# A two-layer graph kernel: three dense slices in other places, small operands in PSUM, and head outputs made before the shares

## The chip, the core and the metric

One core of a Trainium2 chip runs the whole program. Its engines are TensorE (PE), VectorE (DVE), ScalarE (ACT), GpSimd (POOL) and SyncE (SP); the last one only issues DMAs here, and POOL only indirect DMAs (gathers and scatters). The metric is the device time of one execution in microseconds.

## The reference, cut to what matters

```python
edge_index = jnp.stack([src, dst])                  # 25,000 edges, sorted by dst; 100,000 nodes of 32 features
h = jnp.maximum(_layernorm(x, axis=-1), 0.0)
x = x + _L0_gnn_ref(h, src, dst, edge_attr_3, edge_attr_10, edge_weight, L0_gnn_W1, L0_gnn_W2)
h = jnp.maximum(_layernorm(x, axis=-1), 0.0)
x = x + _L1_gnn_ref(h, edge_index, L1_gnn_Wq, L1_gnn_Wk, L1_gnn_Wv, L1_gnn_Wout)
```

Layer 0 makes a message per edge (a tensor product whose weights come from a small network on the edge's features) and adds the messages of a run of edges with one destination to it. Layer 1 is attention with four heads: a score per edge and head, a softmax over the edges of a destination, a weighted sum of the senders' values, an output product. The second `_L1` term contains `x + ...`, so the result holds x, its normalized rows and the attention's output. Most nodes have no edge, and for them only the "dense" rows x + relu(layernorm(x)) count.

## The kernel before

The edges lie as 128 partitions x 196 columns; seven columns are a group, and there are 28 groups. The dense rows are 28 slices of 124 x 29 rows. A slice is loaded into `xin` by SP, summed and centred on DVE (`dense_sums`, `dense_centre`), squared on ACT, summed again (`dense_variance`), its deviation taken on ACT, scaled and added on DVE (`dense_scale`, `dense_add`) and stored by SP. The order of all this work is written out by hand for each engine, with semaphores between engines.

**Phase one** (layer 0) is a loop over the groups. POOL gathers source and destination rows of each column (`x_rows`, L631); DVE normalizes them (`row_sums` L1309, `centre`, `normalize`), PE turns them and makes the tensor product, DVE and ACT multiply it (L1364, L769), DVE halves the products (`halve_rest`, L1350), PE sums them, and DVE makes running sums of messages (L1451). `SLICE1` says which slice goes with which group: 21 slices, all groups but g % 4 = 3. Statistics of the slice lie in group g, its scaling and addition in group g + 1.

**The gap.** The running sums are stored to DRAM, the sums that cross from one partition to the next are repaired by a small turn and scan (`cross`), the corrected row is scattered, and the running sums are loaded back (`s_back`). DVE multiplies them by `is_last` (L1573) and makes 32 backward scans with `holds` (L1576), so that each edge has its destination's total. Between them run the first chunks of a search that finds the row index of each sender: `search_steps` on DVE (L1518), two matmuls per column on PE, a sigmoid with an accumulator on ACT (`compare`, L859), `decode` on DVE (L1524 to L1535). There are 14 chunks of 14 columns; five run here, nine in phase two, one for two groups.

**Phase two** is a loop over the groups again. POOL gathers the senders' sums (L657), DVE adds them to x and centres the rows (`source_rows`, L1609 to L1613), ACT squares (L878), DVE sums the squares (L1630), PE turns the destination rows and makes the query (`query`, L1128 and L1130), and DVE multiplies query and sender rows (L1639) and reduces to scores (L1644). DVE waits for the query immediately before the product:

```python
                if g in SLICE2:
                    dense_scale(SLICE2[g])
                v.drain()
                dve.wait_ge(s_q, g + 1)
                v.tensor_tensor(hprod, tens[b][:, 0:GA * P].rearrange("p (t h f) -> p t h f", t=GA, h=HEADS),
```

Seven slices go with groups 1, 5, 9, ..., 25 (`SLICE2`). While the search runs, PE's order for two groups is: turn g + 1, query g, three pairs of the search, turn g + 2, query g + 1, four pairs. Every `tens` tile is two PSUM banks; a query fills 896 of its 1024 columns.

**Phase three.** After scans for the maximum and the sum of each segment, DVE makes the shares of a group (L1723, L1725) and multiplies the sender rows with them for all heads (`weighted`, L1729); PE turns the seven tiles (L1164), ACT copies them, PE multiplies with the folded weight (L1172), DVE scans, adds the rows (L1740 to L1754), and POOL scatters the rows to the output (L666), a column at a time.

## Time and profile before

| | |
|---|---|
| median of 3 runs | 1258.34 us (1252.8 to 1259.0) |
| profiled execution, its own time | 1253.9 us |
| its span | 1252.1 us |
| busy: DVE, POOL, PE, ACT | 963.5, 839.2, 686.6, 645.6 us |
| mean granted clock of PE | 0.68 of full |

The span is the time between the first and the last instruction of the profile; the execution's own time has 1.8 us around it. Busy time is summed over stages with different limits, so each stage is read by itself.

### The profile page before, as it was taken

To read this page: it belongs to the slowest core of one execution; us is meant where nothing else is said; L and a number is where in the kernel's file an instruction comes from. 1 tells how busy PE (TensorE), PEld (TensorE's weight loads), DVE (VectorE), ACT (ScalarE), POOL (GpSimd) and SP (SyncE) were. 2 spreads that over 40 slices of the span, in tenths; PEclk is the share of its full clock that TensorE was granted. 3 is DMA by queue.
4 is the path that set the end of the run, shared out by engine and by line. 5 is a ranking of instruction groups with operands and counts; after the bars stand their busy time and mean duration, and the time that the engine had idled before them with its cause. 6 is when DMAs were issued, how large, how long until landed. Compare 5 with 4: busy or idle time off the path is not lost.

```text
span 1252.1 us, 14590 instructions
## 1 busy us (share of the span) xinstructions
PE 686.6 (55%) x4324; PEld 543.7 (43%) x4324; DVE 963.5 (77%) x1714; ACT 645.6 (52%) x1657; POOL 839.2 (67%) x796
## 2 busy tenths in 40 slices
PE   1357665857666766566663464555440899940000
PEld 0245553746555555455552232333220898940000
DVE  6489999999998999999955888787888899950000
ACT  1367877777777778687753566665511222200000
POOL 6777777767767677764007877777770477777775
PEclk9877787677877687868675567666765555555555
DMA  3312112123121122221134232232110000000000
GB/s 73 80 27 56 43 42 52 31 52 85 32 58 44 34 51 68 45 56 23 50 102 170 70 96 87 64 97 72 39 30 10 5 12 11 11 10 10 10 10 8
DMA packets 40657, 60.31 MB, mean 48 GB/s; under 512 B 17489, under 2 KB 31077, under 8 KB 40324
## 3 DMA queue, kind: packets, MB, share of 16 engines
q1 hardware_dynamic: 12216, 46.86, 11.6%
q0 software_dynamic: 25184, 12.32, 6.2%
q8 instruction: 35, 0.57, 0.2%
q10 hardware_dynamic: 3180, 0.21, 0.2%
q14 instruction: 42, 0.34, 0.1%
HBM read 40.33 MB, written 19.37 MB: 48 GB/s over the span
## 4 chain that ended last, share of the span: by engine, by line
DVE 40%; POOL 18%; DVEq 13%; issue 10%; PE 9%; ACT 6%; DMA 2%; POOLq 0%; SPq 0%; ACTq 0%
POOL out_dram L666 12%; DVE h1d_or_products L1364 6%; POOL x_rows L631 4%; ACT below L859 3%; DVE h1d_or_products L1350 3%; PE sums L1032 3%; DVE halves_or_steps L1357 2%; POOL agg_or_stacks L657 2%; DVEq L1354 2%; DVE xin L1394 2%; DVE dcen L1389 2%; DVEq L1348 2%; DVEq L1323 1%; DVE h1d_or_products L1451 1%; DVE agg_or_stacks L1341 1%
## 5 line engine op out<-in xcount | busy, mean ns | idle before, releaser
L666 POOL DMA_INDIRECT out_dram<-agg_or_stacks,scatter_index x196 | 195.8, 999 | 110.0 <-issue 61.5
L631 POOL DMA_INDIRECT x_rows<-in_x,src_index x196 | 204.5, 1043 | 96.4 <-issue 49.1
L631 POOL DMA_INDIRECT x_rows<-in_x,dst_index x196 | 218.2, 1113 | 59.8 <-issue 58.2
L657 POOL DMA_INDIRECT agg_or_stacks<-run_sums,sum_row_index x196 | 216.6, 1105 | 60.8 <-issue 56.4
L1364 DVE TENSOR_TENSOR h1d_or_products<-tens,hid 128x768 f32<-128x768 f32 x168 | 155.8, 949 | 11.8 <-PE tens L1026 7.8
L1022 PE MATMUL tens<-w_scalar_stacks,stack_turned 96*128 96x384 bf16 x196 | 65.8, 429 | 100.0 <-DVE h1d_or_products L1364 95.6
L1022 PE MATMUL tens<-w_scalar_stacks,agg_or_stacks 96*128 96x384 bf16 x196 | 66.6, 433 | 95.3 <-DVE h1d_or_products L1364 93.9
L1094 PE MATMUL small<-one_column,halves_or_steps 128*128 128x1 f16 x196 | 37.5, 191 | 104.5 <-ACT below L859 63.9
L769 ACT ACTIVATE h1d_or_products<-tens,hid 128x48 f32<-128x48 f32 x448 | 88.5, 345 | 0.0
L1094 PEld LDWEIGHTS small<-one_column,halves_or_steps 128*128 128x128 f16 x196 | 24.0, 122 | 132.3 <-ACT below L859 80.0
L1032 PE MATMUL sums<-h1d_or_products,ident 128*128 128x192 f32 x448 | 78.9, 330 | 0.0
L1032 PEld LDWEIGHTS sums<-h1d_or_products,ident 128*128 128x128 f32 x448 | 72.2, 190 | 0.0
L1032 PE MATMUL sums<-halves_or_steps,ident 128*128 128x144 f32 x448 | 71.0, 319 | 0.0
L1032 PEld LDWEIGHTS sums<-halves_or_steps,ident 128*128 128x128 f32 x448 | 67.0, 220 | 0.0
L1022 PEld LDWEIGHTS tens<-w_scalar_stacks,stack_turned 96*128 96x128 bf16 x196 | 17.9, 114 | 107.3 <-issue 106.4
L1022 PEld LDWEIGHTS tens<-w_scalar_stacks,agg_or_stacks 96*128 96x128 bf16 x196 | 18.6, 118 | 102.3 <-issue 100.6
L859 ACT ACTIVATE below<-sums,bias_of_src 128x196 bf16<-128x196 f32 x112 | 46.3, 421 | 31.3 <-PE sums L1096 31.3
L946 ACT COPY sameT<-same 128x224 f32<-128x224 f32 x28 | 10.6, 378 | 95.2 <-DVE run L1748 94.7
L751 ACT CAST agg_or_stacks<-agg_or_stacks 128x1680 bf16<-128x1680 f32 x28 | 44.6, 1592 | 22.9 <-DVE agg_or_stacks L1337 22.9
L760 ACT COPY agg_or_stacks<-turnA 96x896 bf16<-96x896 bf16 x42 | 37.8, 901 | 35.6 <-PE turnA L1008 35.6
L1164 PE MATMUL tens<-ident,run 128*128 128x128 f32 x196 | 49.1, 428 | 12.7 <-DVE run L1729 12.7
L1008 PE MATMUL turnA<-identb,agg_or_stacks 128*96 128x128 bf16 x490 | 54.9, 273 | 1.9 <-ACT agg_or_stacks L760 1.9
(283 smaller groups left out, 2270.9 us busy)
## 6 DMA issues: line engine op xcount, KB each, us to landing
src_everywhere<-src_by_columns SPq DMA_DIRECT2D x14, 896.0 KB, 5.0
xin<-in_x SPq DMA_DIRECT2D x27, 449.5 KB
out_dram<-xin SPq DMA_DIRECT2D x27, 449.5 KB
x_rows<-in_x,src_index POOLq DMA_INDIRECT x196, 3.3
x_rows<-in_x,dst_index POOLq DMA_INDIRECT x196, 3.0
run<-run_sums SPq DMA_DIRECT2D x1, 3136.0 KB, 10.3
agg_or_stacks<-run_sums,sum_row_index POOLq DMA_INDIRECT x196, 2.8
out_dram<-agg_or_stacks,scatter_index POOLq DMA_INDIRECT x196, 2.1
```

The lines of the kernel that those rows point to most:

```text
L631: nc.gpsimd.indirect_dma_start(xs[:, t, side, :], None, x, bass.IndirectOffsetOnAxis(ap=idx[:, t:t + 1], axis=0)).then_inc(s_gath[g % LEAD ...
L657: nc.gpsimd.indirect_dma_start(aggr[:, t, :], None, rs, bass.IndirectOffsetOnAxis(ap=ridx[:, t:t + 1], axis=0)).then_inc(s_rsg[g % LEAD2], 16)
L666: nc.gpsimd.indirect_dma_start(out, bass.IndirectOffsetOnAxis(ap=sidx[:, t:t + 1], axis=0), aggr[:, t, :], None, bounds_check=N - 1, oob_i ...
L751: nc.scalar.copy(stack[:, :, 0:SLOTS:2, :], spread(hflat, 2, [P, UNITS * GA, 3, VU])).then_inc(s_hi, 1)
L769: last = nc.scalar.activation(prod[:, 2 * TACT:2 * TACT + 2, j, :], bank[:, :, j * OG:(j + 1) * OG], ACT.Copy, scale=hid[:, b, TACT, j:j + 1])
L859: last = nc.scalar.activation(below[:, t % 4], bank[:, j * T:(j + 1) * T], ACT.Sigmoid, bias=of[:, t:t + 1], scale=256.0, accum_out=to[:, ...
L1008: mm = nc.tensor.transpose(bank[:, i * P:(i + 1) * P], stack[:, c * CH + i].rearrange("p s c -> p (s c)"), identb[:])
L1022: nc.tensor.matmul(bank[:, 0:HID * OG], stackT[b][:, UNITS * t + u, :], w_s[:, i].rearrange("c j o -> c (j o)"), start=(i == 0), stop=(i = ...
L1032: mm = nc.tensor.matmul(sums[:, a * OUTS:b * OUTS].rearrange("p (c o) -> p c o", o=OG), ident[:], halves[:, :, j, :], start=(j == 0), stop ...
L1094: nc.tensor.matmul(parts_of[:, tile:tile + 1], of, one_col[:], start=True, stop=True)
L1164: mm = nc.tensor.transpose(tens[b][:, t * P:(t + 1) * P], zbuf[:, b, t, :], ident[:])
L1364: v.tensor_tensor(prod[:, 2 * t:2 * t + 2], tens[(b + t) % 2][:, :].rearrange("p (a c) -> p a c", a=2)[:, :, 0:HID * OG].rearrange("p a (j ...
```

## The change

1. **Slices.** `SLICE1` becomes 19 slices: one ahead of group 0 (index -1), 18 in the groups. Two (`GAP`) go into the gap, one around `cross` and one before and behind the reload's scans. Phase two keeps seven. SP's weight loads are issued after the first dense loads and the first spread of the senders.
2. **PSUM.** `is_last` and `holds` are copied to PSUM for the gap's product and scans. In phase two the slice's sums and reciprocals and the sums of source and destination rows live in the last 128 columns of `tens[b]`. The wait for the query moves from the product to the head of the group.
3. **Phase three.** The linear map is done before the weighting: PE turns the sender rows (two transposes) and makes each head's output (two matmuls with `ubd`, a block-diagonal weight), for two groups already before the crossing of the scores. DVE multiplies the four heads' outputs with the shares (`ybuf`), sums over the heads, and goes on as before. `share` moves to SBUF. A memset of `ubd` is added at the start.

Cut to its core (blank lines left out); `dsum_p`, `drec_p`, `src_sum`, `dst_sum` are passed to the same instructions as before in the place of SBUF rows.

```diff
@@ -71,9 +71,11 @@
     NP = NG // 2
-    SLICE1 = {g: d for d, g in enumerate(g for g in range(NG) if g % 4 != 3)}
-    SLICE2 = {g: len(SLICE1) + d for d, g in enumerate(g for g in range(NG) if g % 4 == 1)}
-    assert len(SLICE1) + len(SLICE2) == ND
+    SLICE1 = {g: d for d, g in enumerate(g for g in range(-1, NG) if g not in (2, 5, 8, 11, 14, 17, 20, 22, 24, 27))}
+    GAP = (len(SLICE1), len(SLICE1) + 1)
...
-        at = 2 * HEADS * GA
+        at = GA * P
+        dsum_p = [part(bank, at, DR, parts=DP) for bank in tens]
+        drec_p = [part(bank, at, DR, parts=DP) for bank in tens]
+        src_sum = [part(bank, at, GA) for bank in tens]
+        dst_sum = [part(bank, at, BW) for bank in tens]
+        is_last_p = part(tens[0], 0, T)
+        holds_p = part(tens[0], T, T)
...
             spread_src(0)
+            sp.wait_ge(s_w2p, 1)
+            for place, which in enumerate((0, 0, 1, 1, 2, 0)):
+                rows = slice(place * VU, (place + 1) * VU)
+                for u in range(2):
+                    sp.dma_start(w_s[rows, u, :, :], w2s_part[u * VU:(u + 1) * VU, which]).then_inc(s_w2, 16)
+                sp.dma_start(w_v[rows, :, :], w2v_part[:, which]).then_inc(s_w2, 16)
...
                 if c == 1:
                     sp.wait_ge(s_fixd, 16)
                     sp.dma_start(run[:, :, :], rs_rows).then_inc(s_back, 16)
+                if c == 2:
+                    store(GAP[0])
+                if c == 3:
+                    load(GAP[0] + 2)
+            store(GAP[1])
...
                     store(SLICE2[g])
+                if g == 0:
+                    load(GAP[1] + 2)
...
+            dense_square(0)
...
+            dense_deviation(0)
...
                 compare(c, range(PAIRS))
+                if c < len(GAP):
+                    dense_square(GAP[c])
+                    dense_deviation(GAP[c])
...
+            def take_sender(g, b):
+                act.wait_ge(s_zT, g + 1)
+                if past(g, 1):
+                    act.wait_ge(s_y, g - 1)
+                nc.scalar.copy(zT[:, b, 0, :], turn[b][:, 0:P])
+                nc.scalar.copy(zT[0:3 * FEAT, b, 1, :], turn[b][0:3 * FEAT, P:2 * P]).then_inc(s_zS, 1)
+            take_sender(0, 0)
+            take_sender(1, 1)
...
+                g = k * 2 + b
+                output_flags(g, b)
+                if fits(g + 4):
+                    take_sender(g + 4, b)
+            take_sender(2, 0)
+            take_sender(3, 1)
...
-            cross(HEADS, 1)
-            cross(HEADS, 2)
+            def turn_sender(g, b):
+                pe.wait_ge(s_bq, g + 1)
                 if past(g, 1):
                     pe.wait_ge(s_zS, g - 1)
+                elif b == 0:
+                    pe.wait_ge(s_hdS, NG)
                 else:
-                    pe.wait_ge(s_qfree, NG)
-                for t in range(GA):
-                    mm = nc.tensor.transpose(tens[b][:, t * P:(t + 1) * P], zbuf[:, b, t, :], ident[:])
-                mm.then_inc(s_zT, 1)
+                    pe.wait_ge(s_cnt, NCHUNK * PAIRS)
+                rows = cols(aggr, g).rearrange("p t f -> p (t f)")
+                nc.tensor.transpose(turn[b][:, 0:P], rows[:, 0:P], ident[:])
+                nc.tensor.transpose(turn[b][0:3 * FEAT, P:2 * P], rows[:, P:], ident[:]).then_inc(s_zT, 1)
             def outputs(g, b):
                 pe.wait_ge(s_zS, g + 1)
                 if past(g, 1):
                     pe.wait_ge(s_yread, g - 1)
-                for t in range(GA):
-                    mm = nc.tensor.matmul(turn[b][:, t * FEAT:(t + 1) * FEAT], zT[:, b, t, :], ust[:],
-                                          start=True, stop=True)
-                mm.then_inc(s_y, 1)
+                else:
+                    pe.wait_ge(s_qfree, NG)
+                nc.tensor.matmul(tens[b][:, 0:4 * P], zT[:, b, 0, :], ubd[:, :, :].rearrange("p t e -> p (t e)"),
+                                 start=True, stop=True)
+                nc.tensor.matmul(tens[b][:, 4 * P:GA * P], zT[0:3 * FEAT, b, 1, :],
+                                 ubd[0:3 * FEAT, 0:3, :].rearrange("p t e -> p (t e)"),
+                                 start=True, stop=True).then_inc(s_y, 1)
             def group3(k, b):
+                if fits(g + 2):
+                    outputs(g + 2, b)
+                if fits(g + 4):
+                    turn_sender(g + 4, b)
+            turn_sender(0, 0)
+            turn_sender(1, 1)
+            outputs(0, 0)
+            outputs(1, 1)
+            turn_sender(2, 0)
+            turn_sender(3, 1)
+            cross(HEADS, 1)
+            cross(HEADS, 2)
...
+            dense_sums(0)
+            v.drain()
+            dense_centre(0)
...
+            dense_variance(0)
...
             def cross(n, done, far):
                 v.drain().then_inc(s_ends, 1)
+                if done == 0:
+                    dense_sums(GAP[0])
+                    v.drain()
+                    dense_centre(GAP[0])
                 dve.wait_ge(s_endT, done + 1)
...
             search_steps(0)
+            v.tensor_copy(is_last_p, is_last[:])
+            v.tensor_copy(holds_p, holds[:])
             v.drain()
             v.tensor_copy(ends[:, 0, :], runT[:, (NG - 1) % 2, :, GA])
...
             v.tensor_scalar(same_far[:], same[:], FAR, -FAR, ALU.mult, ALU.add)
+            dense_variance(GAP[0])
+            dense_scale(GAP[0])
+            dense_add(GAP[0])
+            dense_sums(GAP[1])
+            v.drain()
+            dense_centre(GAP[1])
+            dense_variance(GAP[1])
             dve.wait_ge(s_back, 16)
-            v.tensor_tensor(run[:, :, :], run[:, :, :], spread(is_last[:], 2, [P, T, FEAT]), ALU.mult)
+            v.tensor_tensor(run[:, :, :], run[:, :, :], spread(is_last_p, 2, [P, T, FEAT]), ALU.mult)
             v.drain()
             for f in range(FEAT):
+                v.tensor_tensor_scan(run[:, ::-1, f], holds_p[:, ::-1], run[:, ::-1, f], carry[:, 1, f:f + 1],
...
+            dense_scale(GAP[1])
+            dense_add(GAP[1])
+            def dst_centre(j, total):
...
+            def source_rows(k, b, total):
...
             def group2(k, b, found):
                 g = k * 2 + b
                 if found and b == 0:
                     search_steps(k + C1)
+                dve.wait_ge(s_q, g + 1)
                 if g in SLICE2:
-                    dense_sums(SLICE2[g])
+                    dense_sums(SLICE2[g], dsum_p[b])
                     v.drain()
-                    dense_centre(SLICE2[g])
+                    dense_centre(SLICE2[g], dsum_p[b])
                 if g % NB == 0 and g // NB + 2 < NBLK:
+                    dst_centre(g // NB + 2, dst_sum[b])
...
                 if g in SLICE2:
                     dense_variance(SLICE2[g])
                 if fits(g + 1):
-                    source_rows(k + b, 1 - b)
+                    source_rows(k + b, 1 - b, src_sum[b])
                 if g in SLICE2:
-                    dense_scale(SLICE2[g])
-                v.drain()
-                dve.wait_ge(s_q, g + 1)
+                    dense_scale(SLICE2[g], drec_p[b])
+                v.drain()
                 v.tensor_tensor(hprod, tens[b][:, 0:GA * P].rearrange("p (t h f) -> p t h f", t=GA, h=HEADS),
                                 spread(cols(aggr, g), 2, [P, GA, HEADS, FEAT]), ALU.mult).then_inc(s_qfree, 1)
...
+            def shares(g, b):
                 at = slice(g * GA, (g + 1) * GA)
                 v.reciprocal(share[:, b], seg_b[:, :, at])
                 v.drain()
                 v.tensor_tensor(share[:, b], share[:, b], seg_m[:, :, at], ALU.mult)
...
             def group3(k, b):
                 g = k * 2 + b
-                if fits(g + 2):
-                    weighted(g + 2, b)
-                else:
-                    v.drain()
+                dve.wait_ge(s_y, g + 1)
+                v.tensor_tensor(ybuf, tens[b][:, 0:GA * P].rearrange("p (t h f) -> p t h f", t=GA, h=HEADS),
+                                share[:, b].rearrange("p h t -> p t h")[:, :, :, None]
+                                .to_broadcast([P, GA, HEADS, FEAT]), ALU.mult).then_inc(s_yread, 1)
                 v.tensor_tensor(ysum, cols(h1d, g), spread(cols(rows_scale_p, g), 2, [P, GA, FEAT]), ALU.mult)
                 v.tensor_copy(yrowT[:, :, 0:1], yrunT[:, 1 - b, :, GA:])
-                dve.wait_ge(s_y, g + 1)
-                v.tensor_copy(yrowT[:, :, 1:].rearrange("p f t -> p t f"),
-                              turn[b][:, 0:GA * FEAT].rearrange("p (t f) -> p t f", t=GA)).then_inc(s_yread, 1)
-                v.drain()
+                v.drain()
+                v.tensor_reduce(yrowT[:, :, 1:].rearrange("p f t -> p t f"), ybuf.rearrange("p t h f -> p t f h"),
+                                AX, ALU.add)
                 v.tensor_tensor(ysum, ysum, cols(x1d, g), ALU.add)
+                v.drain()
                 dve.wait_ge(s_yflag, g + 1)
                 v.tensor_tensor_scan(yrunT[:, b].rearrange("p f t -> p (f t)"),
                                      yflagT[:, b].rearrange("p f t -> p (f t)"),
                                      yrowT.rearrange("p f t -> p (f t)"), 0.0, ALU.mult, ALU.add).then_inc(s_yfree, 1)
                 v.tensor_tensor(ytmp, yrowT[:, :, 1:], spread(cols(first_run_p, g), 1, [P, FEAT, GA]), ALU.mult)
                 v.drain()
-                v.tensor_tensor(yfirst, yfirst, ytmp, ALU.add)
                 v.tensor_tensor(cols(aggr, g), yrunT[:, b, :, 1:].rearrange("p f t -> p t f"), ysum,
                                 ALU.add).then_inc(s_orow, 1)
-            weighted(0, 0)
-            weighted(1, 1)
+                v.tensor_tensor(yfirst, yfirst, ytmp, ALU.add)
+                if fits(g + 1):
+                    shares(g + 1, 1 - b)
+                v.drain()
+            shares(0, 0)
+            v.drain()
             group3(0, 0)
             group3(0, 1)
```

## Rows read from the trace of the kernel before

**Rows 1.** The table of windows, two stages: window, its length, busy us (instructions) of each engine, granted PE clock, DMA share, GB/s.

```profile
60.00:647.00 587.00, 391.11 (x2879) 323.17 (x2879) 546.44 (x832) 436.59 (x971) 380.56 (x350) 0.77 0.20 48
...
708.00:945.00 237.00, 121.74 (x550) 67.66 (x548) 194.76 (x323) 127.06 (x440) 177.07 (x170) 0.67 0.23 66
```

**Rows 2.** Groups of POOL by line, whole span: busy us, mean ns; idle before, releasers.

```profile
L657 POOL DMA_INDIRECT agg_or_stacks<-run_sums,sum_row_index x196 | 216.6, 1105 | 60.8 <-issue 56.4 <-ACT below L859 3.0 <-DMA run_sums<-fixrow,first_row_index 1.4
...
L666 POOL DMA_INDIRECT out_dram<-agg_or_stacks,scatter_index x196 | 195.8, 999 | 110.0 <-issue 61.5 <-DVE agg_or_stacks L1754 48.5
```

**Rows 3.** Groups of DVE by line, window 707 to 945.

```profile
L1639 DVE TENSOR_TENSOR features_or_scores<-tens,agg_or_stacks 128x896 f32<-128x896 f32 x28 | 30.6, 1092 | 9.7 <-PE tens L1130 7.6
...
L1609 DVE TENSOR_TENSOR agg_or_stacks<-agg_or_stacks,x_rows 128x224 f32<-128x224 f32 x28 | 10.7, 382 | 3.3 <-DMA agg_or_stacks<-run_sums,sum_row_index 3.3
...
L1383 DVE TENSOR_REDUCE dstat<-dsqr 124x29 f32<-124x928 f32 x7 | 7.8, 1120 | 5.2 <-ACT dsqr L728 5.2
...
L1524 DVE CAST found_i<-counts_greater 128x14 int32<-128x14 f32 x10 | 2.2, 223 | 9.8 <-ACT below L859 9.8
```

**Rows 4.** Groups of DVE by line, whole span, shapes apart.

```profile
L1374 DVE TENSOR_REDUCE dstat<-xin 124x29 f32<-124x928 f32 x28 | 31.1, 1111 | 0.0
```

**Rows 5.** Timeline of DVE, phase one: start us, duration us, instruction, idle before.

```profile
159.72 1.76 DVE L1350 TENSOR_TENSOR h1d_or_products<-h1d_or_products 128x1536 f32<-128x1536 f32 x1
...
181.85 1.76 DVE L1350 TENSOR_TENSOR h1d_or_products<-h1d_or_products 128x1536 f32<-128x1536 f32 x1
...
583.10 1.76 DVE L1350 TENSOR_TENSOR h1d_or_products<-h1d_or_products 128x1536 f32<-128x1536 f32 x1
```

**Rows 6.** Timeline of DVE, start of phase one.

```profile
46.17 0.62 DVE L1309 TENSOR_REDUCE stat<-x_rows 128x14 f32<-128x448 f32 x1 [6.28 <-DMA x_rows<-in_x,dst_index]
...
60.37 0.62 DVE L1309 TENSOR_REDUCE stat<-x_rows 128x14 f32<-128x448 f32 x1 [3.51 <-DMA x_rows<-in_x,dst_index]
...
80.12 0.62 DVE L1309 TENSOR_REDUCE stat<-x_rows 128x14 f32<-128x448 f32 x1 [1.71 <-DMA x_rows<-in_x,dst_index]
```

**Rows 7.** Timeline of DVE and ACT, the gap, and a table load.

```profile
655.55 0.28 DVE L1546 TENSOR_TENSOR endT<-flagT,small 32x127 f32<-32x127 f32 x1 [6.90 <-PE small L1104]
...
661.45 0.42 ACT L859 ACTIVATE below<-sums,bias_of_src 128x196 bf16<-128x196 f32 x1 [5.41 <-PE sums L1096]
...
667.56 0.41 ACT L859 ACTIVATE below<-sums,bias_of_src 128x196 bf16<-128x196 f32 x1
...
670.61 6.69 DVE L1573 TENSOR_TENSOR run<-run,is_last 128x6272 f32<-128x6272 f32 x1 [9.97 <-DMA run<-run_sums]
...
770.18 1.28 ACT L859 ACT_TABLE_LOAD   x1
```

**Rows 8.** Timeline of DVE and PE, phase two, groups 1 and 17.

```profile
726.34 1.09 DVE L1644 TENSOR_REDUCE features_or_scores<-features_or_scores 128x28 f32<-128x896 f32 x1
...
730.17 1.49 PE L1130 MATMUL tens<-gbd,features_or_scores 96*128 96x384 f32 x2
...
872.28 1.09 DVE L1644 TENSOR_REDUCE features_or_scores<-features_or_scores 128x28 f32<-128x896 f32 x1
...
876.12 1.07 PE L1130 MATMUL tens<-gbd,features_or_scores 96*128 96x384 f32 x2
```

**Rows 9.** Timeline of DVE, phase two, groups 3 and 15.

```profile
746.30 0.38 DVE L1630 TENSOR_REDUCE halves_or_steps<-features_or_scores 128x7 f32<-128x224 f32 x1
...
749.93 1.09 DVE L1639 TENSOR_TENSOR features_or_scores<-tens,agg_or_stacks 128x896 f32<-128x896 f32 x1 [2.03 <-PE tens L1130]
...
859.44 1.09 DVE L1639 TENSOR_TENSOR features_or_scores<-tens,agg_or_stacks 128x896 f32<-128x896 f32 x1 [2.02 <-PE tens L1130]
```

**Rows 10.** Timeline of POOL, the gap.

```profile
671.79 6.33 POOL L657 DMA_INDIRECT agg_or_stacks<-run_sums,sum_row_index  x1 [0.30 <-issue]
```

**Rows 11.** Timeline of DVE, start of phase three.

```profile
972.56 0.34 DVE L1723 RECIPROCAL sums<-features_or_scores 128x28 f32<-128x28 f32 x1
...
983.01 0.56 DVE L1754 TENSOR_TENSOR agg_or_stacks<-run,small 128x224 f32<-128x224 f32 x1
```

93 lines of the change are left out of this document (35 added, 58 removed).

## Prediction

> **What bounds the kernel now.** I read the page first: VectorE (DVE) is busy 77% of the span, GpSimd (POOL) 67%, and no engine near full, so the answer differs by stage. I therefore cut the span into stages with the table of windows [rows 1]. In phase one (60 to 647 us) DVE works 546 of 587 us: DVE is the bound. In phase two (708 to 945) it works 195 of 237 us, and POOL's row of the lines view shows that its 196 gathers ran back to back [rows 2]: 216.6 us busy plus 56.4 + 3.0 us of the fixed 0.3 us between two instructions. So two engines run nearly the same length side by side there. The DVE waits of that stretch [rows 3] say which of them holds the other: DVE waited 3.3 us in all for gathered rows, once, but 9.8 us for ScalarE (ACT)'s comparisons and 7.6 for PE's queries. DVE and its partners bound phase two; POOL trails just behind. In phase three POOL bounds: 196 scatters, 195.8 us busy and 61.5 us of issue, and its only large wait is for the first group's rows (48.5 us in all) [rows 2]. What comes before the first scatter counts in full, and what DVE does per group afterwards is free as long as a group takes under 7 x 1.30 = 9.1 us.
>
> **Phase one: three slices fewer among the groups.** A dense slice is three reductions or centrings of 1.11 us, a scaling of 1.13 and an addition like it, 0.33 for the reciprocal [rows 4] (the first of them; the others are read in the same view): 5.9 us of DVE. It is not worth 5.9 us when removed. Twenty groups with 15 slices lie between the starts 159.72 and 583.10, that is 423.4 us; a group that holds both halves of a slice lasts 22.13 [rows 5], twenty of them would last 442.6, so each of the five left-out slices saved (442.6 - 423.4)/5 = 3.8 us; the rest became a wait for PE and ACT. Groups 0 to 27 hold 21 slices before and 18 after: -11.5 us. One slice moves ahead of group 0. Its sums and centring fall into the 6.3 us in which DVE waits for the second group's gathers, and its variance (1.1) ahead of a 3.5 us wait [rows 6]: hidden. Its scaling and addition (2.6 with the reciprocal and drains) come behind that wait, in group 0; the next wait for gathers is 1.7 us [rows 6], so 0.9 stays. If the cover at 60 us were gone, it would be 3 more. The queue of SP now sends the two first dense loads and the spread of the senders before the 18 small weight loads. These took SP from 27.8 to 39.2 us; the spread waits for a round trip of about 12 us behind the loads, which ends near 27 if it starts near 14: nothing, bound 3 us, and DVE has 5 us of slack there. The memset of the wider weight (0.5 us) is done before the first gather can start. Phase one: **-10.6**, bounds -5 (half of the saving) and -16 (three whole slices of DVE work, no wait).
>
> **The gap (647 to 708).** The copies of two flag rows (0.7 us) and the sums and centring of slice 19 (2.3) lie in DVE's 6.9 us wait for PE [rows 7]: nothing. The rest of slice 19 and the first half of slice 20 lie in the 10.0 us wait for the reload [rows 7]. On DVE alone that is 1.1 + 0.1 + 0.3 + 1.1 + 1.1 (slice 19) + 1.1 + 1.1 + 1.1 = 7.1 and would fit. But ACT runs comparison 1 between the two slices: it ended at 668.0, a sqrt between two sigmoids costs a table load of 1.28 us each way [rows 7], and the comparison now starts at 663.5 instead of 661.5. It ends at 670.0, the square of slice 20 at 671.0, the variance on DVE at 672.2, against 670.6 for the reload: +1.6. The scaling and addition of slice 20 stand behind the 32 scans, with no wait to hide them: +2.7. SP queues the two stores behind the reload: nothing. The flags in PSUM leave a 196-element scan or the long product at one element per cycle, as the products of 896 elements read from PSUM (1092 ns) and from SBUF (1088) last the same: 0, with 2 us either way for 32 scans. Gap: **+4.3**, bounds +1 and +8.
>
> **Phase two: where DVE waits for the query.** The seven slices stay. What changes is the place of one wait. Before, DVE waited for query g just ahead of its product; between the head of the group and that point stood the slice's sums, centring and variance, the destination block, the source variance and the next source rows. Now the small operands lie in the second bank of the query's own tens tile, so the wait stands at the head and all this is queued behind it. What is late next: ACT's squares and the comparisons of the second half, which need DVE's source rows, then the decode, then the next steps. PE can't be earlier: in an odd group its query stands behind the third pair of search half 0, that behind ACT's first comparison, that behind the squares of source rows that DVE finished one product and one reduction (2.4 us) before the head.
> The head of odd slice group 1 is the end of the reduction, 727.43; the query ended at 731.66: 4.2 us. In group 17, the last of five such groups with a search, 873.37 and 877.19: 3.8 [rows 8]; between them I read 4.0, 4.2 and 4.2. Sum **20.5**. In groups 3, 7, 11 and 15 DVE already waits 2.0 us (group 11 less) [rows 9] (the first and the last), at the product. Now the source variance and next source rows (1.52 us from 746.30, with the drain) come after the same moment instead of before: 4 x 1.5 = **6.0**. The same reading gives 1.6 at group 0, 0.6 at group 18, and 0 in even groups (query 0.3 to 2.4 us earlier than the head) and from 19 on: **2.2**. Against this stands the 3.3 us of wait for gathers near 914, which goes. Sum **+25.4**. Bounds: below -3, if every head wait were taken out of a later wait; above +31, if the even groups, with margins of 0.3 us, wait as well.
>
> **The stall of the gathers.** POOL's gather that started at 671.79 took 6.33 us instead of 0.94, to 0.8 us after the end of DVE's long product with its flags in SBUF [rows 10]. Matching all long gathers to the ends of DVE instructions with two SBUF inputs, 17 of the 32 us that phase two's gathers exceed 196 x 0.94 belong to instructions that now have one input in PSUM. POOL is then done some 17 us sooner. Since DVE ends phase two, I price this at nothing beyond the 3.3.
> The Trainium skill ("SBUF — State Buffer", Who interferes with whom) says that a two-input VectorE instruction contends only with GpSimd instructions that read SBUF, and infers that descriptor writing is not among them. The trace disagrees: 6.33 us against 0.94. By the page POOL would gain nothing; my sum is the same by both.
>
> **Phase three.** From the first reciprocal of the shares at 972.56 to the first output rows at 983.57 pass 11.0 us [rows 11]: three groups' weighted rows, PE's transposes, ACT's copies and PE's products in a row. After, PE has made two groups of head outputs during the score scans (two queries' worth, 3.2 us each, and four transposes, from 943.3 to about 951.5; its next call is at 952.4, so it is just hidden). DVE then needs reciprocal, share, product 1.0, rows and copy 0.5, reduction 1.0, sum 0.4, scan 0.6, first-run product 0.4, output 0.6, with drains: 5.1. Gain **-5.9**. Afterwards a group is about 6.1 us of DVE, 4.2 of PE and 1 of ACT against POOL's 9.1: free. The new product reads one input from PSUM and one from SBUF, as the score product does (1092 ns, [rows 3]); its reduction with a stride of a head is bounded by the plain one (1.1) and, from the strided copy's 0.56 against 0.39, by 1.6: a gain of 5.4 to 5.9.
>
> **Sum.** -10.6 + 4.3 + 25.4 - 5.9 = **+13.2 us**. The profiled run took 1253.9 us, 1.8 more than its span of 1252.1; that gives 1267.1. The median shown is 4.4 above the profiled run, its runs lie from 1252.8 to 1259.0. I predict **1268**.
>
> **Rivals.** (A) The head waits are absorbed. DVE waits 9.8 us for comparisons before its decodes and 5.2 for squares [rows 3]; if ACT and PE use the head waits to run ahead, up to 15 us come back: -2 us, about 1256. For it: the waits are there. Against: the comparison that a decode waits for is released by DVE's source rows, which move back with the head. A full clock on PE in the odd groups does about the same (each query 3.2 us at the 1.2 GHz level, half at 2.4; 9 x 1.6 = 14 us); the granted clock was 0.67 in the stretch [rows 1]. Chance 0.18 for both.
> (B) Faster: POOL, not DVE, sets the end of phase two. Place: DVE's first addition of gathered rows. Then the head waits and the gap cost nothing, and the 17 us of stall come off: -10.6 - 17 - 5.9 = -33, about 1221 to 1225; with half of it, 1240. It decides if DVE's waits for gathers, 3.3 us now, are really more than the 29 us of head waits; against it speaks that one wait in 28 groups. Chance 0.13.
> (C) Worse than forecast, 1275 to 1285: even groups wait too, and the gap's chain slips. Chance 0.09.
> The forecast itself, 1260 to 1275, has 0.60.
>
> **Chances and range.** 0.5% (6.3 us) is about what a measurement of this kernel can tell from no change. Slower by more: the forecast less its lower edge, and C: 0.66. Within: A and that edge: 0.20. Faster: B and A's lower end: 0.14. The range 1248 to 1280 leaves out B and the far end of C; the forecast's own is 1260 to 1275.
>
> **What would show it.** In the profile after: waits of DVE for PE's query of about 30 us in phase two instead of 7.6, most before the dense sums (nine groups); phase two some 25 us longer; groups of phase one at 22.1, 20.3 and 20.1 us with ten short of a slice; the gathers' mean under 1.05 us and no gather of 6 us; first scatter about 5 us after the first reciprocal. I am wrong if the query is ready at the head of the slice groups, if pairs of groups in phase two last as before, or if DVE is seen waiting for gathers.

## The result, and the profile after it

The changed kernel takes **1269.03 us** (median of 4 runs, 1267.34 to 1269.28). The kernel before, run beside it on the same chip, takes 1255.57 us (4 runs, 1252.01 to 1259.0). The ratio is 1.01, with a 95% interval of 1.0072 to 1.0129: slower by 1%. The four runs of the kernel before lie in two pairs, 1252.0 and 1252.8, 1258.3 and 1259.0 (experiment 8 comes back to this); against the lower pair the change costs 1.3%, against the upper one 0.8%. The profiled execution took 1267.34 us, its span is 1265.5 us.

I cut both traces at the same instructions. Each stage ends with the last instruction of its kind on the engine that sets it.

| stage | before | after | difference | forecast |
|---|---|---|---|---|
| start to the end of the last running-sum scan (phase one) | 647.3 | 636.7 | -10.6 | -10.6 |
| from there to the first addition of gathered rows (gap) | 70.5 | 74.5 | +4.0 | +4.3 |
| from there to the last reduction of the scores (phase two) | 226.7 | 252.4 | +25.8 | +25.4 |
| score scans, to the first reciprocal of the shares | 28.1 | 27.8 | -0.2 | 0 |
| first reciprocal to first scatter | 11.9 | 6.8 | -5.1 | -5.9 |
| first scatter to last scatter | 258.2 | 257.7 | -0.5 | 0 |

The table of windows for phases one and two, after: window, length, busy us (instructions) of each engine (PE, its weight loads, DVE, ACT, POOL), granted PE clock, DMA share, GB/s.

```profile
60.00:637.00 577.00, 389.08 (x2879) 322.17 (x2879) 533.00 (x818) 433.65 (x966) 388.10 (x350) 0.80 0.19 46
...
712.00:964.00 252.00, 125.04 (x549) 69.85 (x549) 184.84 (x307) 121.95 (x430) 153.56 (x152) 0.68 0.22 63
```

Beside [rows 1], DVE has 13 us less work in phase one, and phase one is 10.6 us shorter. The second window of [rows 1] begins 9.8 us before the stage does, so the two can't be set side by side. Cut at the stage's own ends, DVE is busy 184.9 us of 226.5 before (718 to 944.5) and 185.3 of 252.5 after (711.2 to 963.7). It has no more to do in phase two, it waits. The granted clock in these two windows is 0.68 before and after. The groups of DVE by line in that stage say for what (busy us, mean ns; idle before, and what ended it):

```profile
L1705 DVE TENSOR_TENSOR features_or_scores<-tens,agg_or_stacks 128x896 f32<-128x896 f32 x28 | 30.6, 1091 | 2.5
...
L1674 DVE TENSOR_TENSOR agg_or_stacks<-agg_or_stacks,x_rows 128x224 f32<-128x224 f32 x28 | 10.7, 381 | 0.0
...
L1697 DVE TENSOR_REDUCE halves_or_steps<-features_or_scores 128x7 f32<-128x224 f32 x28 | 10.6, 379 | 13.7 <-PE tens L1163 13.7
...
L1419 DVE TENSOR_REDUCE tens<-xin 124x29 f32<-124x928 f32 x7 | 7.9, 1125 | 20.8 <-PE tens L1163 20.8
...
L1428 DVE TENSOR_REDUCE dstat<-dsqr 124x29 f32<-124x928 f32 x7 | 7.8, 1120 | 5.2 <-ACT dsqr L751 5.2
...
L1653 DVE TENSOR_TENSOR x_rows<-x_rows,run 128x896 f32<-128x896 f32 x5 | 5.4, 1084 | 1.7 <-PE tens L1163 1.7
...
L1573 DVE CAST found_i<-counts_greater 128x14 int32<-128x14 f32 x10 | 2.0, 195 | 10.4 <-ACT below L884 10.4
```

The product L1705 no longer waits for PE. Three instructions that stand at the head of a group do instead: the slice's sums (L1419, 20.8 us), the source variance (L1697, 13.7) and the destination rows (L1653, 1.7). That is 36.2 us of waits for PE where [rows 3] had 7.6. The waits for squares and comparisons are as long as before (5.2, and 10.4 against 9.8), so nothing was absorbed, and the wait of 3.3 us for gathered rows is gone. The sum of the waits for PE, for comparisons and for gathers: (36.2 - 7.6) + 0.6 - 3.3 = +25.9, against 25.8 measured between the ends of the stage.

One head wait in the timeline of DVE, at group 1, the group of [rows 8]:

```profile
721.45 1.09 DVE L1710 TENSOR_REDUCE features_or_scores<-features_or_scores 128x28 f32<-128x896 f32 x1
726.83 1.13 DVE L1419 TENSOR_REDUCE tens<-xin 124x29 f32<-124x928 f32 x1 [4.29 <-PE tens L1163]
```

And the same for group 3, which holds no slice ([rows 9] have 2.03 us at the product there):

```profile
744.86 1.09 DVE L1710 TENSOR_REDUCE features_or_scores<-features_or_scores 128x28 f32<-128x896 f32 x1
...
749.50 0.39 DVE L1697 TENSOR_REDUCE halves_or_steps<-features_or_scores 128x7 f32<-128x224 f32 x1 [3.55 <-PE tens L1163]
```

POOL's groups by line show faster gathers with a lot of slack in front of them (1016 ns against 1105 in [rows 2]; waits for ACT's comparisons 25.5 us against 3.0), and scatters that are as before:

```profile
L680 POOL DMA_INDIRECT agg_or_stacks<-run_sums,sum_row_index x196 | 199.2, 1016 | 82.8 <-issue 53.6 <-ACT below L884 25.5 <-DVE sum_row_index L1584 2.0
L689 POOL DMA_INDIRECT out_dram<-agg_or_stacks,scatter_index x196 | 195.3, 996 | 130.0 <-DVE agg_or_stacks L1812 69.8 <-issue 60.2
```

In the gap, the timeline of all engines shows why the reload's product starts late. It is no longer the reload that DVE waits for, but ACT's square of slice 20, which stands behind comparison 1:

```profile
658.99 0.20 ACT L884 ACTIVATION_READ_ACCUMULATOR below<-sums,bias_of_src 128x1 f32 x1
659.09 0.97 ACT L751 ACTIVATE dsqr<-dcen 124x928 f32<-124x928 f32 x1
...
660.09 1.12 DVE L1428 TENSOR_REDUCE dstat<-dsqr 124x29 f32<-124x928 f32 x1 [3.78 <-ACT dsqr L751]
660.14 0.94 POOL L680 DMA_INDIRECT agg_or_stacks<-run_sums,sum_row_index  x1 [0.30 <-issue]
661.12 6.68 DVE L1635 TENSOR_TENSOR run<-run,tens 128x6272 f32<-128x6272 f32 x1
661.37 0.32 ACT L755 ACTIVATE dstat<-dstat,eps 124x29 f32<-124x29 f32 x1
661.39 0.94 POOL L680 DMA_INDIRECT agg_or_stacks<-run_sums,sum_row_index  x1 [0.30 <-issue]
```

POOL's gathers beside the long product L1635 take 0.94 us each; in [rows 10] one took 6.33.

The start of phase three in the timeline of DVE, to be read beside [rows 11]:

```profile
991.50 0.33 DVE L1789 RECIPROCAL run<-features_or_scores 128x28 f32<-128x28 f32 x1
991.91 0.19 DVE L1791 TENSOR_TENSOR run<-run,features_or_scores 128x28 f32<-128x28 f32 x1
992.17 1.09 DVE L1796 TENSOR_TENSOR run<-tens,run 128x896 f32<-128x896 f32 x1
...
993.73 1.69 DVE L1802 TENSOR_REDUCE run<-run 128x224 f32<-128x896 f32 x1
...
996.86 0.55 DVE L1812 TENSOR_TENSOR agg_or_stacks<-run,small 128x224 f32<-128x224 f32 x1
```

No wait is left in it, and the output rows come 5.4 us after the reciprocal instead of 10.5.

### The profile page after: what moved, and what is told of

Its sections match the earlier page's. It is cut to its first block, busy times and chain, and to the rows that moved or that the text cites. A ratio compares the mean times of both kernels' runs of the same rounds, so it can differ in the third digit from the quotient of the medians.

```text
span 1265.5 us, 13814 instructions
## 1 busy us (share of the span) xinstructions
PE 657.3 (52%) x3904; PEld 462.2 (37%) x3904; DVE 1000.1 (79%) x1717; ACT 635.7 (50%) x1661; POOL 828.4 (65%) x796
## 4 chain that ended last, share of the span: by engine, by line
DVE 45%; DVEq 15%; PE 13%; POOL 9%; issue 8%; ACT 8%; DMA 0%; POOLq 0%; ACTq 0%
POOL out_dram L689 6%; DVE h1d_or_products L1409 5%; DVE run L1802 3%; POOL x_rows L654 3%; ACT below L884 3%; PE sums L1065 3%; DVE h1d_or_products L1395 3%; DVE run L1796 2%; DVEq L1399 2%; DVE halves_or_steps L1402 2%; DVE xin L1439 2%; DVE dcen L1434 2%; ACT h1d_or_products L792 2%; PE tens L1055 2%; DVEq L1393 2%
## 5 line engine op out<-in xcount | busy, mean ns | idle before, releaser
L654 POOL DMA_INDIRECT x_rows<-in_x,src_index x196 | 213.3, 1088 | 79.0 <-issue 50.6
L680 POOL DMA_INDIRECT agg_or_stacks<-run_sums,sum_row_index x196 | 199.2, 1016 | 82.8 <-issue 53.6
L1206 PE MATMUL tens<-ubd,run 128*128 128x512 f32 x56 | 52.6, 1038 | 75.7 <-DVE run L1796 70.7
L783 ACT COPY stack_turned<-turnB 96x896 bf16<-96x896 bf16 x42 | 37.8, 901 | 38.2 <-PE turnB L1041 38.1
L1041 PE MATMUL turnB<-identb,agg_or_stacks 128*96 128x128 bf16 x490 | 54.8, 272 | 0.2 <-DVE agg_or_stacks L1390 0.2
L774 ACT CAST agg_or_stacks<-agg_or_stacks 128x1680 bf16<-128x1680 f32 x28 | 44.6, 1592 | 19.6 <-DVE agg_or_stacks L1382 19.6
```

What stands on the lines that cost most here:

```text
L654: nc.gpsimd.indirect_dma_start(xs[:, t, side, :], None, x, bass.IndirectOffsetOnAxis(ap=idx[:, t:t + 1], axis=0)).then_inc(s_gath[g % LEAD ...
L680: nc.gpsimd.indirect_dma_start(aggr[:, t, :], None, rs, bass.IndirectOffsetOnAxis(ap=ridx[:, t:t + 1], axis=0)).then_inc(s_rsg[g % LEAD2], 16)
L783: nc.scalar.copy(stackT[b][:, c * CH:(c + 1) * CH, :].rearrange("c u e -> c (u e)"), turn[(b + c) % 2][0:KU, :].bitcast(BF16)[:, 0:CH * P] ...
L1041: mm = nc.tensor.transpose(bank[:, i * P:(i + 1) * P], stack[:, c * CH + i].rearrange("p s c -> p (s c)"), identb[:])
L1206: nc.tensor.matmul(tens[b][:, 0:4 * P], zT[:, b, 0, :], ubd[:, :, :].rearrange("p t e -> p (t e)"), start=True, stop=True)
```

## The experiments

My theory was that the place of one wait costs some 25 us and the rest of the change gains some 12. The first four kernels test the wait from both sides. The next test the stall of the gathers, phase three by itself, and what can be had beyond. Kernel 3 means the kernel of experiment 3, and so on. Ratios are to the kernel before, in the same series of runs, with their 95% intervals; experiments 1 to 4 are one series, 5, 6, 9 and 10 a second, 7, 8 and 11 a third. "Phase two", "gap" and the rest are the stages of the table above.

**1. The kernel before, with nothing changed but the wait.**

```diff
             def group2(k, b, found):
...
+                dve.wait_ge(s_q, g + 1)
                 if g in SLICE2:
                     dense_sums(SLICE2[g])
...
                 v.drain()
-                dve.wait_ge(s_q, g + 1)
                 v.tensor_tensor(hprod, ...)
```

> The kernel before with one line moved: the wait for the query from the product to the head of the group. Theory: 28.7 us of head waits less 3.3 us of wait for gathers, +25 us, ratio 1.020, about 1281 us. Rival (the waits are absorbed in this kernel by DVE's waits for comparisons, 9.8 us, and squares, 5.2 us): +10 to +13 us. Rival (DVE's wait for gathers returns because the gathers are slower without the operands in PSUM): more than +28 us.

Measured: 1278.71 us, ratio 1.0195 (1.0162 to 1.0228), phase two 253.7. The theory held. The groups of DVE by line (phase two) have the waits of the changed kernel (13.8 and 20.7 us) in a kernel that has no other part of the change:

```profile
L1631 DVE TENSOR_REDUCE halves_or_steps<-features_or_scores 128x7 f32<-128x224 f32 x28 | 10.6, 379 | 13.8 <-PE tens L1130 13.8
...
L1374 DVE TENSOR_REDUCE dstat<-xin 124x29 f32<-124x928 f32 x7 | 7.8, 1118 | 20.7 <-PE tens L1130 20.7
```

**2. The changed kernel with phase two's small operands back in SBUF, the wait left at the head.** Is it the wait that costs, or the operands in PSUM?

```diff
-                    dense_sums(SLICE2[g], dsum_p[b])
+                    dense_sums(SLICE2[g])
...
-                    source_rows(k + b, 1 - b, src_sum[b])
+                    source_rows(k + b, 1 - b, stat_b[:, 1 - b, 0, :])
```

(and so for the centring, the reciprocals and the destination rows)

> The changed kernel with the five small operands of phase two in SBUF again, the wait for the query still at the head. Theory (the wait alone costs): 1269 us, within 2 us of the changed kernel, with gathers a little longer than 1016 ns on average. Rival (operands in PSUM cost or save DVE time themselves): 3 us or more away from it.

Measured: 1267.47 us, ratio 1.0106 (1.0074 to 1.0139), phase two 253.8: as the changed kernel (1.01). So with the wait at the head, the placement of these operands is worth nothing in the time, though POOL's gathers are 4.2 us longer in sum (203.4 against 199.2). No run has the operands in PSUM and the wait at the product.

**3. The same, with the wait back at the product.**

```diff
-                dve.wait_ge(s_q, g + 1)
                 if g in SLICE2:
...
                     dense_scale(SLICE2[g])
                 v.drain()
+                dve.wait_ge(s_q, g + 1)
                 v.tensor_tensor(hprod, ...)
```

> The changed kernel with phase two as before: the five small operands in SBUF again and the wait for the query just ahead of the product. Theory (the wait at the head of the group costs phase two its 25.8 us): 1269.0 - 25.8 = 1243 us, ratio 0.990 to before; DVE waits 2.0 us for the query in groups 3, 7, 11, 15 and hardly elsewhere. Rival (the time came from elsewhere, as from the slices in the gap that delay every later stage): above 1260 us. Second rival (POOL holds phase two once DVE is early): between 1225 and 1235, or DVE waits for gathers.

Measured: 1238.07 us, ratio 0.9874 (0.9843 to 0.9905), phase two 223.3. It beat the forecast of 1243. Between kernels 2 and 3 only the wait differs: 29.4 us. This is more than 25.8, since the wait of 3.3 us for gathers does not come back: POOL's last gather starts at 914.3 instead of 935.6.

```profile
L1705 DVE TENSOR_TENSOR features_or_scores<-tens,agg_or_stacks 128x896 f32<-128x896 f32 x28 | 30.6, 1092 | 9.9 <-PE tens L1163 7.8
```

**4. The changed kernel, wait at the head, but PE's query earlier.** If a late query is what the head waits for, moving it up PE's queue must shorten the wait with the operands still in PSUM.

```diff
+                if not (found and b == 1):
+                    if fits(g + 1):
+                        turn_rows(g + 1)
+                    query(g, b)
+                if found and b == 0:
+                    search(k + C1, HALVES[0][:2])
+                    turn_rows(g + 2)
+                    query(g + 1, 1)
+                    search(k + C1, HALVES[0][2:])
+                elif found:
+                    search(k + C1, HALVES[1])
```

> The changed kernel with PE's order changed for the nine pairs of groups with a search: the turn and the query of the odd group stand ahead of the third pair of the first search half, so they no longer wait for ACT's first comparison. Theory (the odd query is late because of its place in PE's order): each odd head wait is some 1.4 us shorter (4.2 to 2.8), 9 x 1.4 = 12.6 us, about 1256 us. Rival (the query itself, or ACT's copies ahead of it, is what is late): no change, 1269 us.

Measured: 1243.92 us, ratio 0.9927 (0.9901 to 0.9954), phase two 229.9: 12 us better than expected. In the slice groups the waits fell from 20.8 to 11.1 us. In groups 3, 7, 11 and 15 the wait of 13.7 us went altogether, and that I had not counted in full:

```profile
L1425 DVE TENSOR_REDUCE tens<-xin 124x29 f32<-124x928 f32 x7 | 7.9, 1125 | 11.1 <-PE tens L1163 11.1
```

**5. Kernel 3 with the gap's flags back in SBUF: what is the stall of the gathers worth?**

```diff
-            v.tensor_copy(is_last_p, is_last[:])
-            v.tensor_copy(holds_p, holds[:])
...
-            v.tensor_tensor(run[:, :, :], run[:, :, :], spread(is_last_p, 2, [P, T, FEAT]), ALU.mult)
+            v.tensor_tensor(run[:, :, :], run[:, :, :], spread(is_last[:], 2, [P, T, FEAT]), ALU.mult)
```

(and `holds` in the scans)

> The version with the wait at the product and the small operands of phase two in SBUF, now with the gap's two flag rows in SBUF as before. My theory: DVE's long products with two SBUF inputs stall POOL's gathers again (the one of 6.3 us near 672 comes back, and the gap's stall goes from some 4 to 16 us), the last gather starts some 10 to 12 us later than 914.3, DVE's wait for gathered rows of up to 3.3 us comes back in phase two: phase two 226 instead of 223.3, total +3, some 1241 where that version has 1238. Rival: POOL has slack in every group and nothing changes (1238), although the gathers are slower. Second rival: the flags in PSUM cost DVE something in its scans, then this is faster (1236).

Measured: 1240.34 us, ratio 0.9896 (0.9874 to 0.9917). The timelines of POOL and DVE and POOL's groups by line have the long gather back, 7.25 us beside DVE's product from 661.02 to 667.70, and 219.3 us of gathers instead of 202.4:

```profile
660.03 0.94 POOL L680 DMA_INDIRECT agg_or_stacks<-run_sums,sum_row_index  x1 [0.30 <-issue]
...
661.02 6.68 DVE L1633 TENSOR_TENSOR run<-run,is_last 128x6272 f32<-128x6272 f32 x1
...
661.27 7.25 POOL L680 DMA_INDIRECT agg_or_stacks<-run_sums,sum_row_index  x1 [0.30 <-issue]
```

The last gather starts at 928.9 (14.6 us later than in kernel 3), DVE waits 3.5 us for gathered rows again, phase two is 226.9 instead of 223.3. So 14.6 us of POOL are worth 3.6 us of time in the traces. The two ratios differ by 0.0022, some 2.8 us, and their intervals overlap; the trace's wait carries this reading more than the times do.

**6. The kernel before with phase three alone.** The edit is part 3 of the change, with SP's weight loads behind the first dense loads as in part 1.

> The kernel before, with only the new order of phase three (heads' outputs on PE ahead of the shares, the product with the shares and the strided reduction on DVE), and the small weight loads behind the first dense loads. My theory: phase three is bound by POOL's scatters, so only what comes ahead of the first scatter counts: first reciprocal to first scatter about 6.8 us instead of 11.9, total -5.1 us, some 1248 where before is 1253. The rest of the scatters 258 us, as before. Rival: DVE's fuller groups (6.1 us) slow POOL's scatters, or the outputs made ahead lengthen the score scans: then 0 to +5. Second rival: the gathers of phase two last as long as before, so a DVE that is no faster there shows nothing else: phase two 226.7, gap 70.5.

Measured: 1252.83 us (12 runs, 1245.68 to 1254.04), ratio 0.9984 (0.9965 to 1.0003). First reciprocal to first scatter is 6.8 us instead of 11.9, as expected, and yet the time is that of before. My theory fell short: the 5.1 us were gained and 4.8 us lost in phase two, 231.5 us instead of 226.7, a stage whose code on DVE and POOL had not been touched. DVE's waits for gathered rows are 8.2 us instead of 3.3: 1.1 near 919 instead of the 3.3 near 917, and 7.1 at the last group. The timelines of SP, POOL and DVE at the last group:

```profile
934.92 0.27 SPq L546 DMA_DIRECT2D out_dram<-xin  x1
```

```profile
934.99 0.94 POOL L672 DMA_INDIRECT agg_or_stacks<-run_sums,sum_row_index  x1 [0.30 <-issue]
```

```profile
943.47 0.39 DVE L1642 TENSOR_TENSOR agg_or_stacks<-agg_or_stacks,x_rows 128x224 f32<-128x224 f32 x1 [7.11 <-DMA agg_or_stacks<-run_sums,sum_row_index]
```

SP issues the store of the last slice (356.5 KB) at 934.92. POOL issues the last gather just after it, from 934.99 to 935.93. DVE's wait for the last group's rows ends at 943.4, 7.5 us after that issue, where the median gather lands in 2.6 us. In the kernel before, the store came at 936.81 and the last gather had started at 935.63: the gather was just ahead, and DVE did not wait.

```profile
935.63 0.94 POOL L657 DMA_INDIRECT agg_or_stacks<-run_sums,sum_row_index  x1 [0.30 <-issue]
...
936.81 0.27 SPq L539 DMA_DIRECT2D out_dram<-xin  x1
```

Two of the 12 runs, at 1245.7 and 1247.9 us, lie below the other ten (1250.9 to 1254.0), as they would if the gather came first in them; no profile fell on them.

**7 and 8. The store held behind the last gathers,** in kernel 6 and in the kernel before.

```diff
             def store(d):
                 n = rows_of(d)
                 sp.wait_ge(s_ddone, d + 1)
+                if d == ND - 1:
+                    sp.wait_ge(s_rsg[(NG - 1) % LEAD2], ((NG - 1) // LEAD2 + 1) * (16 * GA))
```

> The version with the new phase three alone, whose profiled run gave back 5 us: its last dense store was issued at 934.92, the last gather of phase two only at 934.99 to 935.93, and that gather landed at 943.4, 7.1 us late for DVE; in the kernel before, the store came at 936.81, behind the last gather. Here SP holds this one store until the last gathers have landed. My theory: the wait of 7.1 us goes, phase two is 226.7 or less, the whole 5.1 us of phase three shows in the time: some 1247, ratio 0.9955, and the spread of the runs is small. Rival: the late gather has another cause (a DMA of the weights, an instruction fetch), then the wait stays and the time is 1252 to 1253.

Measured: 1249.09 us (10 runs, 1247.82 to 1251.51), ratio 0.9948 (0.993 to 0.9966), phase two 226.6. The store of 356.5 KB was issued at 937.75 and the last gathered rows cost DVE 1.9 us instead of 7.1:

```profile
937.69 0.39 DVE L1644 TENSOR_TENSOR agg_or_stacks<-agg_or_stacks,x_rows 128x224 f32<-128x224 f32 x1 [1.87 <-DMA agg_or_stacks<-run_sums,sum_row_index]
```

So the order of store and gather is what cost phase two its time. With it out of the way phase three is worth what its stage shows: kernel 8 below, the kernel before with the same hold, takes 1254.13 us in this series, 5.0 more, and the stage shows 5.1. The ratio to the kernel before without the hold gives 6.5 us (0.0052 x 1254.8), since that kernel's median holds runs of two lengths.

> The kernel before with the same hold of its last dense store. Its runs lie between 1250.6 and 1260.3 with a group of 4 in 17 above 1257. My theory: these are the runs in which the store comes ahead of the last gather (some 5 to 7 us); with the hold they are gone, all runs lie from 1250 to 1254, the median stays at 1252 (ratio 0.997). Rival: the spread of before is something else (the chip, the clock) and stays.

Measured: 1254.13 us (12 runs, 1251.73 to 1255.09), ratio 0.9989 (0.9975 to 1.0004). In the same series the kernel before ran 21 times: 15 runs from 1251.8 to 1255.6, none between, and 6 from 1258.7 to 1260.5. With the hold none of 12 is above 1255.1. That is what the theory expects (runs and median lie 1 to 2 us above the figures expected, and the short runs of the kernel before do so too in this series), and it would explain why medians of few runs of the kernel before lie anywhere from 1252 to 1258. It stays an inference: no profile fell on one of the longer runs, and if 6 in 21 were still long, 12 short ones in a row would come by chance about once in fifty such series.

**9. Kernel 3 with slice 20's scaling and addition inside the scans.**

```diff
             for f in range(FEAT):
...
+                if f == 10:
+                    dense_scale(GAP[1])
+                    dense_add(GAP[1])
...
-            dense_scale(GAP[1])
-            dense_add(GAP[1])
```

> The version with the wait at the product, and the scaling and addition of slice 20 moved from behind the 32 scans of the gap into DVE's wait for PE's third cross-over (3.8 us wide) inside them. My theory: 2.7 us of DVE work behind the scans go into that wait: gap 72.1 instead of 74.5, total -2.4, some 1236 (ratio to before 0.985). Rival: the wait moves on, since what DVE waits for there depends on DVE's own earlier work: gap 74.5, total the same.

Measured: 1235.27 us, ratio 0.9855 (0.9832 to 0.9878), the gap 71.7 us instead of 74.5. The gain in the stage is as expected; the ratios of kernels 3 and 9 differ by 0.0019, some 2.4 us, and their intervals overlap. The hole that took the 2.6 us was one of 2.45 us for ACT's comparison (L1573), not PE's crossing that I had named. In kernel 3:

```profile
679.46 0.17 DVE L1573 CAST found_i<-counts_greater 128x14 int32<-128x14 f32 x1 [2.45 <-ACT below L884]
```

In kernel 9 the wait is gone:

```profile
677.06 0.31 DVE L1432 RECIPROCAL dstat<-dstat 124x29 f32<-124x29 f32 x1
677.45 1.12 DVE L1434 SCALAR_TENSOR_TENSOR dcen<-dcen,dstat 124x928 f32<-124x928 f32 x1
678.65 1.12 DVE L1439 TENSOR_TENSOR xin<-xin,dcen 124x928 f32<-124x928 f32 x1
679.69 0.21 DVE L1573 CAST found_i<-counts_greater 128x14 int32<-128x14 f32 x1
```

**10. Kernel 9 with PE's order of kernel 4 as well.**

> The version of e7 (wait at the product, slice 20 in the hole) with PE's new order in phase two as well: query of the odd group ahead of the third pair of search half 0. My theory: the waits of DVE for PE's queries at the product (four odd groups without a slice, 7.8 us in all) go; the searches behind them end no later than DVE needs them, as half 0's last pairs wait for ACT's comparison anyway: phase two 223.3 less 6 to 8, total some 1229. Rival A: the third pair's search is now later, ACT's comparison of the last pairs ends later and DVE's decode waits longer for it: nothing gained (1236). Rival B: DVE is faster than POOL's gathers now, and a wait for gathered rows takes the place: phase two 221, some 1234.

Measured: 1236.69 us, ratio 0.9871 (0.9849 to 0.9892): nothing gained. That is the time of rival A, but not its place, the decode. DVE's waits for PE are gone (7.1 us), the decode's waits are the same (9.9 against 9.6), there is no wait for gathers, but the wait for ACT's squares of the slices grew from 5.2 to 11.9 us:

```profile
L1434 DVE TENSOR_REDUCE dstat<-dsqr 124x29 f32<-124x928 f32 x7 | 7.8, 1120 | 11.9 <-ACT dsqr L751 11.9
```

The timeline of ACT at group 1 shows how. The third pair of the search now comes behind the query on PE, ACT waits 1.91 us for it, and the square stands behind that comparison: it starts at 721.94, where it started at 720.86 in kernel 9.

```profile
721.12 0.42 ACT L884 ACTIVATE below<-sums,bias_of_src 128x196 bf16<-128x196 f32 x1 [1.91 <-PE sums L1129]
...
721.94 0.97 ACT L751 ACTIVATE dsqr<-dcen 124x928 f32<-124x928 f32 x1
```

**11. The early query only where there is no slice** (groups 3, 7, 11, 15).

```diff
+                early = found and k % 2 == 1
-                if not (found and b == 1):
+                if not (early and b == 1):
...
-                if found and b == 0:
+                if early and b == 0:
```

> The version with the wait at the product and slice 20 in the hole, with PE's query ahead of the third pair only in the groups 3, 7, 11 and 15, which hold no slice. Having it in all groups gained nothing: the waits of 7.1 us for PE went, but DVE's wait for ACT's square of the slice grew from 0.75 to 1.7 to 2.3 us in the groups 1, 5, 9, 13 and 17 (the comparison of the third pair now ends later, and the square stands behind it). My theory: here the 7.1 us go and the waits for squares stay 0.75: phase two 216 to 217 instead of 222.7, total some 1229. Rival: in the groups without a slice the later third pair costs the decode the same (its waits 9.6 us grow), or the gathers hold DVE now: 1233 to 1236.

Measured: **1232.04 us**, ratio 0.9812 (0.9784 to 0.9839), phase two 217.5 instead of kernel 9's 222.7. Those four groups' pairs of products lie 3.9 us apart instead of 5.3 to 5.8, the squares cost 5.2 us again, and a first wait for gathered rows (0.7 us) says that POOL is close behind once more:

```profile
L1682 DVE TENSOR_TENSOR agg_or_stacks<-agg_or_stacks,x_rows 128x224 f32<-128x224 f32 x28 | 10.7, 382 | 0.7 <-DMA agg_or_stacks<-run_sums,sum_row_index 0.7
L1435 DVE TENSOR_REDUCE dstat<-dsqr 124x29 f32<-124x928 f32 x7 | 7.8, 1120 | 5.2 <-ACT dsqr L751 5.2
```

It is the fastest of all, 22.8 us below the median of the kernel before in its series (1254.8). It is 3 us above what I expected, but the kernel before is 2.7 us higher in this series than in that of kernel 9; by the ratios (0.9812 against 0.9855) the gain is 5.4 us, and by the stage 5.2.

## Why the prediction was right, point by point

**The sum.** The forecast was +13.2 us, and the two spans differ by 13.4 (1252.1 and 1265.5). That it fits to 0.2 us is luck: the stages are off by +0.8 (phase three), +0.4 (phase two), -0.3 (gap) and, in the two stages forecast at 0, by -0.2 and -0.5, and these cancel. No stage is off by more than 0.8 us, and the mechanisms are those forecast.

**The head waits** (forecast 20.5 + 6.0 + 2.2, less 3.3). Measured: 20.8 us at the slice groups (4.29, 3.71, 4.29, 4.24, 4.29), 13.7 - 7.6 = 6.1 in groups 3, 7, 11 and 15, 1.7 at group 0. The 0.6 of group 18 did not show. Experiment 1 gives the same waits in the kernel before and experiment 3 takes them away, so this cause is shown from both sides. It could be read off because in the trace of before both moments stand side by side: the end of the reduction ahead of a group, and the end of its query [rows 8].

**Phase one** (forecast -10.6, measured -10.6). That a slice counts for 3.8 us and not for its 5.9 us of work on DVE held in the sum. The parts (-11.5 for the three, +0.9 for the one ahead of group 0) were not measured each for itself, but the distances between the groups' halved products (L1350 before) are as forecast: 21.9 to 22.5 us at groups 4, 7, 10, 13, 16 and 19, which hold both halves of a slice, and 19.6 to 20.6 at those between them.

**The gap** (forecast +4.3, measured +4.0). The step from ACT's comparison to the square of slice 20 was right in kind and large by 0.5: the product started 1.1 us late, not 1.6. The scaling and addition behind the scans cost 2.7 as forecast.

**Phase three** (forecast -5.9, measured -5.1). The mis-sized term is the strided reduction over the heads: I took it at the plain one's 1.1 us and gave 1.6 as the bound; it lasts 1.69. The rest of the sum held: nothing waits, and the scatters take as long as before.

**The stall of the gathers** was forecast at 17 us of POOL, and the gathers' sum fell by 17.4 (216.6 to 199.2). It was priced at nothing beyond the wait of 3.3 us, and experiment 5 confirms that as the size of it: 14.6 us of POOL are worth 3.6. The Trainium skill ("SBUF — State Buffer", Who interferes with whom) counts an instruction with two SBUF inputs as contending with GpSimd work that reads SBUF, and infers that the writing of descriptors for a transfer is not held up. Experiments 3 and 5 differ in where the flags lie, and the gather beside the long product takes 0.94 us or 7.25. By the inference the issue would not stall, and the measurement decides against that. Which part of the issue stalls is not shown: a gather here also reads its row index from SBUF (`sum_row_index`). One reading of [rows 2] in the prediction was off without effect: the 3.0 us beside the 56.4 are waits for ACT's comparisons, not the fixed gap between two instructions.

**The rivals.** A: the waits for comparisons and squares did not shrink (15.6 us after, 15.0 before), and the clock in the stretch stayed near 0.68, so neither half of it holds. B: DVE did not wait for gathers once. C: even groups do not wait from 2 to 16. What I did not foresee was an uncertainty of the kernel before itself, the race of the last store with the last gather. It is worth some 5 to 7 us, as much as the smaller terms, and moves the ratio of a few runs by up to 0.5%. It did not decide the direction here, and the changed kernel is free of it: its last gather starts at 929.45 and its last store at 955.97.

**What the parts add up to**, from the ratios: phase three 0.9948 (with the store held), the slices on top of it 0.9896, the flags in PSUM 0.9874, the head wait 1.0106 with the operands in SBUF and 1.01 with them in PSUM. The ratios come from three series, and the step of the flags (0.0022) is within their intervals. The gains together are some 1.3%, and the wait at the head, which the operands in PSUM brought with them, costs 2.3%.

## What to carry to other kernels

A small operand that is put beside a large result can bring that result's wait with it. Here the operands gained nothing and the wait cost 26 us (experiment 1) to 29 (experiments 2 and 3). Before sharing a bank, read in the trace when the other tenant is written, and count everything that will stand behind the wait. A queue's order should be changed only in the groups that wait for it: on top of kernel 9, the same edit of PE's order gained nothing over all groups and 5 us of phase two in the four where no slice's square stood behind it. When a gain does not arrive, look for a transfer that was just in time before: here a store issued 2 us earlier was enough to put the last gather behind it.

## What the runs showed of the hardware that I had not expected

- A gather and a store from different queues can delay each other, and their order decides: the rows of a group whose last gather was issued just behind the start of a 356.5 KB store from SP came 7.5 us after that issue, where the median gather of that kernel lands in 2.6, and DVE waited 7.1 us. With the store issued behind the gathers DVE waited 1.9 us (kernel 7), 0.5 (kernel 8) or not at all (the profile of the kernel before). The Trainium skill ("DMA: Bandwidth & Descriptors", Issuing engines are not separate DMA queues) says that transfers run on the same engines and interleave, whichever engine started them. The trace agrees that SP's store and POOL's gather do not run apart from each other; how the engines shared them, no view here shows.
- A reduction of 128x896 values over a stride (the heads, 32 values apart) takes 1.69 us, over neighbouring values 1.09. The first also writes 224 values a partition, the second 28; what of the 0.6 us is the stride and what the writing, no run separates.
- A gather's issue on POOL beside a product with two SBUF inputs lasted until after that product's end (6.33 us in the kernel before and 7.25 in kernel 5, the products 6.69 and 6.68), and 0.94 us beside the same product with one input in PSUM.
